# Delta stage: the squares of queries and keys from GpSimd to ScalarE, from the second pair of heads on

### What is the reference?

```python
q = _l2norm(_short_conv(x @ Wq, conv_q))   # per head; _short_conv ends in silu
k = _l2norm(_short_conv(x @ Wk, conv_k))
v = _short_conv(x @ Wv, conv_v)
g = -exp(A_log) * softplus(x @ Wf1 @ Wf2 + dt_bias)
def _l2norm(x):
    return x * rsqrt(sum(x * x, -1, keepdims=True) + 1e-06)
# then, token by token, with state S per head:
S = S * exp(g_t); kv = k_t @ S; upd = (v_t - kv) * b_t
S = S + outer(k_t, upd); o_t = (q_t @ S) * scale
```

### What was edited?

The four squares of each pair but the first are issued by ScalarE, as an activation with the function Square, in the same slots of part A, behind the slot's Silu. They wait for what they waited for on GpSimd, and count on a tally of ScalarE. GpSimd keeps the squares of the first pair, which signal a semaphore of their own.

```diff
         a_lin, b_kk, b_turned, b_zl, b_tl, c_turned, c_kt, c_rl, c_ul, c_ol, c_sl, c_nl, c_wl = tallies(
             "pe", a_lin=16, b_kk=2 * (LEVELS + 1), b_turned=2 * (LEVELS - 1), b_zl=2 * LEVELS, b_tl=2 * (LEVELS - 1), c_turned=PB, c_kt=PB, c_rl=PB * (NC_ - 1), c_ul=PB * NC_, c_ol=PB * OC,
             c_sl=PB * (NC_ - 1), c_nl=PB, c_wl=KC)
-        (a_took, a_silu, a_rs, a_abs, a_soft, a_ln, a_nega, a_dec, b_ts, b_zed, c_tt, c_kst, c_gs, c_u, c_o, c_sq, c_log, c_rs) = tallies(
-            "act", a_took=16, a_silu=6, a_rs=4, a_abs=PB, a_soft=PB, a_ln=PB, a_nega=2, a_dec=PB, b_ts=2 * (LEVELS - 1), b_zed=4 * (LEVELS - 1), c_tt=PB,
+        (a_took, a_silu, a_sq, a_rs, a_abs, a_soft, a_ln, a_nega, a_dec, b_ts, b_zed, c_tt, c_kst, c_gs, c_u, c_o, c_sq, c_log, c_rs) = tallies(
+            "act", a_took=16, a_silu=6, a_sq=4, a_rs=4, a_abs=PB, a_soft=PB, a_ln=PB, a_nega=2, a_dec=PB, b_ts=2 * (LEVELS - 1), b_zed=4 * (LEVELS - 1), c_tt=PB,
             c_kst=PB, c_gs=PB, c_u=PB * NC_, c_o=PB * OC, c_sq=PB, c_log=PB, c_rs=PB)
         a_conv, a_less, a_sp, a_nrm, a_nrm_k, b_init, b_m, b_got, b_tm, b_t2, c_r, c_s, c_nrm, c_add = tallies(
             "dve", a_conv=6 * TAPS, a_less=PB, a_sp=3 * PB, a_nrm=PB, a_nrm_k=PB, b_init=1, b_m=2 * LEVELS, b_got=2 * (LEVELS + 1), b_tm=2 * LEVELS, b_t2=2 * (LEVELS - 1), c_r=PB * (NC_ - 1),
             c_s=PB * (NC_ - 1), c_nrm=PB, c_add=KC)
-        a_sq, a_ks, b_kd, b_qd, b_dec, c_gate = tallies(
-            "pool", a_sq=4, a_ks=PB, b_kd=2 * (LEVELS + 1), b_qd=2 * (LEVELS + 1), b_dec=2 * LEVELS, c_gate=PB)
+        a_ks, b_kd, b_qd, b_dec, c_gate = tallies(
+            "pool", a_ks=PB, b_kd=2 * (LEVELS + 1), b_qd=2 * (LEVELS + 1), b_dec=2 * LEVELS, c_gate=PB)
         w_high = [Tally(signals(f"dl_w_high{m}")) for m in range(D_MATS)]
         w_low = [Tally(signals(f"dl_w_low{m}")) for m in range(D_MATS)]
         given["act"] += w_high
...
             given["dve" if m in SPLIT_LOW_DVE.values() else "pool"].append(tally)
         beta_lin, beta_got, beta_stored = signals("dl_beta_lin"), signals("dl_beta_got"), signals("dl_beta_stored")
         f1_lin, f1_high, f1_low = signals("dl_f1_lin"), signals("dl_f1_high"), signals("dl_f1_low")
-        beta_in = signals("dl_beta_in")
+        beta_in, first_squared = signals("dl_beta_in"), signals("dl_first_squared")
         f1_weight_high, f1_weight_low = signals("dl_f1_weight_high"), signals("dl_f1_weight_low")
         mask_in, cleared = signals("dl_mask_in"), signals("dl_cleared")
         first_turned, first_values = signals("dl_first_turned"), signals("dl_first_values")
...
                 elif e0 in (QS0, KS0):
                     n = e - QS0
                     width = HALF_T if e0 == QS0 else T
-                    pe.wait_ge(*a_sq.at(i, square_of(i, n)))
+                    pe.wait_ge(*(a_sq.at(i - 1, square_of(i, n)) if i else (first_squared, square_of(i, n))))
                     mm = nc.tensor.matmul(out[:, 0:width], ones, norm[:, n, 0:width], start=True, stop=True)
                 else:
                     pe.wait_ge(*a_silu.at(i, silu_of(i, V0 + b)))
...
                     act.wait_ge(*a_conv.at(i, conv_of(i, n)))
                     body = (yq, yk, vc)[m][:, b, :]
                     nc.scalar.activation(body, body, ACT.Silu).then_inc(a_silu.sem, 1)
+                if i and at in SQUARE:
+
+                    n = SQUARE.index(at)
+                    m, b = n // PB, n % PB
+                    act.wait_ge(*a_silu.at(i, silu_of(i, n)))
+                    if m == 0:
+                        act.wait_ge(*a_nrm.at(i - 1, b + 1))
+                    else:
+                        act.wait_ge(*a_nrm_k.at(i - 1, b + 1))
+                    nc.scalar.activation(norm[:, n, 0:(HALF_T, T)[m]], (yq, yk)[m][:, b, :], ACT.Square).then_inc(a_sq.sem, 1)
                 if at in softs:
                     b = softs.index(at)
                     act.wait_ge(*a_abs.at(i, b + 1))
...
                 if i == 1:
                     A(0, s + STEPS, k)
                 p = i % 2
-                split_low, squares, times_beta = of(i, SPLIT_LOW_POOL, SPLIT_LOW_POOL_FIRST), of(i, SQUARE, SQUARE_FIRST), of(i, TIMES_BETA, TIMES_BETA_FIRST)
+                split_low, squares, times_beta = of(i, SPLIT_LOW_POOL, SPLIT_LOW_POOL_FIRST), of(i, (), SQUARE_FIRST), of(i, TIMES_BETA, TIMES_BETA_FIRST)
                 if (s, k) in split_low:
                     m = split_low[s, k]
                     split(split_of(i, m), m)
...
                     m, b = n // PB, n % PB
                     body = (yq, yk)[m][:, b, :]
                     pool.wait_ge(*a_silu.at(i, silu_of(i, n)))
-                    if m == 0:
-                        pool.wait_ge(*a_nrm.at(i - 1, b + 1))
-                    else:
-                        pool.wait_ge(*a_nrm_k.at(i - 1, b + 1))
-                    nc.gpsimd.tensor_tensor(norm[:, n, 0:(HALF_T, T)[m]], body, body, ALU.mult).then_inc(a_sq.sem, 1)
+                    nc.gpsimd.tensor_tensor(norm[:, n, 0:(HALF_T, T)[m]], body, body, ALU.mult).then_inc(first_squared, 1)
                 if (s, k) in times_beta:
                     b = times_beta.index((s, k))
                     if b == 0:
```

### What did one profiled run look like?

The page is one execution under the profiler, slowest core; times in us unless marked ns, Lnnn a source line. Parts: engine busy times, 40 slices in busy tenths (PEclk is TensorE's granted clock), DMA queues, the critical chain, the costliest instruction groups (busy, mean ns, idle before and its releaser), DMA issues. The chain is left out here.

```text
span 896.0 us, 16154 instructions; the slowest of 8 cores (892.2 to 896.0 us)
## 1 busy us (share of the span) xinstructions
PE 836.8 (93%) x5002; PEld 692.3 (77%) x5002; DVE 618.3 (69%) x1315; ACT 590.1 (66%) x1344; POOL 500.7 (56%) x642
## 2 busy tenths in 40 slices
PE   7977999999989999996899999999999999999998
PEld 4436888888777888765788889888898888988777
DVE  4545556665665988679788897887978879765431
ACT  3955666667646666585776868768687686863642
POOL 0113555555415856236878687786877878776400
PEclk9979999999999999998999999999999999999999
DMA  7010455111023221061101002020020201000000
GB/s 235 0 43 36 134 195 184 48 48 48 1 85 71 72 71 48 11 196 47 54 25 54 1 24 68 24 67 1 25 67 25 66 2 36 1 13 1 1 1 12
DMA packets 20435, 48.04 MB, mean 54 GB/s; under 512 B 4704, under 2 KB 8288, under 8 KB 19456
## 3 DMA queue, kind: packets, MB, share of 16 engines
q1 hardware_dynamic: 20208, 46.89, 17.1%
q10 hardware_dynamic: 144, 0.13, 0.0%
HBM read 46.68 MB, written 0.33 MB: 52 GB/s over the span
## 5 line engine op out<-in xcount | busy, mean ns | idle before, releaser
L2262 POOL TENSOR_TENSOR dl_sides<-dl_sides,dl_dec 128x512 f32<-128x512 f32 x112 | 140.4, 1253 | 72.5 <-PE dl_k L1680 72.4
L1680 PE MATMUL dl_k<-dl_sides 128*128 128x128 f32 (+1 forms) x896 | 110.9, 276 | 2.2 <-POOL dl_sides L2262 1.2
L1680 PEld LDWEIGHTS dl_k<-dl_sides 128*128 128x128 f32 x896 | 107.5, 193 | 4.4 <-POOL dl_sides L2262 1.4
L826 POOL TENSOR_TENSOR att_prob<-att_prob,att_inv 128x128 f32<-128x128 f32 (+1 forms) x64 | 44.7, 720 | 84.4 <-DVE att_inv L857 84.4
L1638 PE MATMUL dl_a<-XN_part,dl_w_part 128*128 128x512 f32 (+2 forms) x360 | 79.0, 356 | 10.5 <-DVE dl_yq L2064 8.6
L1954 ACT ACTIVATE dl_z<-dl_t 64x128 f32<-64x128 f32 x192 | 52.1, 271 | 33.4 <-PE dl_t L1706 29.7
L1638 PEld LDWEIGHTS dl_a<-XN_part,dl_w_part 128*128 128x128 f32 x360 | 55.6, 191 | 20.8 <-DVE dl_yq L2064 10.2
L2143 DVE TENSOR_TENSOR dl_tm<-dl_tm,dl_t 128x256 f32<-128x256 f32 x112 | 46.6, 416 | 35.8 <-PE dl_t L1715 34.4
L1225 POOL TENSOR_TENSOR moe_up_part<-moe_up,moe_up_part 128x512 fp32r<-128x512 f32 x25 | 36.5, 1461 | 48.2 <-ACT moe_up_part L1165 48.2
L1706 PEld LDWEIGHTS dl_t<-dl_tm,dl_mt 128*128 128x128 f32 x384 | 47.8, 190 | 15.4 <-issue 11.2
L1706 PE MATMUL dl_t<-dl_tm,dl_mt 128*128 128x128 f32 x384 | 53.1, 280 | 4.4 <-ACT dl_ts L1941 3.8
(11 more groups left out here) (362 smaller groups left out, 2307.3 us busy)
## 6 DMA issues: line engine op xcount, KB each, us to landing
dw_proj<-in_delta_w SPq DMA_DIRECT2D x8, 1152.0 KB, 6.4
att_w<-in_attn_w SPq DMA_DIRECT2D x16, 512.0 KB, 4.5
moe_up<-in_ff_up SPq DMA_DIRECT2D x5, 1024.0 KB, 7.6
dl_beta<-beta_rows SPq DMA_DIRECT2D x16, 256.0 KB, 3.5
moe_down<-in_ff_down SPq DMA_DIRECT2D x5, 512.0 KB, 8.3
dw_out<-in_delta_w SPq DMA_DIRECT2D x8, 256.0 KB, 6.3
moe_share<-route_rows SPq DMA_DIRECT2D x8, 256.0 KB, 3.3
moe_up<-in_ff_up SPq DMA_DIRECT2D x1, 1280.0 KB, 8.8
```

Of the source, the lines that this page charges most:

```text
L826: nc.gpsimd.tensor_tensor(part, part, inv[:, u % 2, i:i + 1].broadcast_to([P, (i + 1) * P]), ALU.mult).then_inc(normed.sem, 1)
L1680: mm = nc.tensor.matmul(bank_k[b][:, c * CH:c * CH + reads * HALF], ks[p][:, at], second, start=True, stop=True)
L2262: nc.gpsimd.tensor_tensor(both, both, bcast(d.rearrange("p n two -> p two n"), 3, half), ALU.mult).then_inc(b_kd.sem, 1)
```

### What were the times without the change?

| | |
|---|---|
| time, median of 3 runs | 900.09 us (898.65 to 902.65) |
| the profiled execution, its own time | 897.85 us |
| its span, slowest core | 896.0 us (cores 892.2 to 896.0) |
| busy in the span | PE 93%, DVE 69%, ACT 66%, POOL 56% |
| granted TensorE clock, mean of the cores | 0.985 to 0.990 |
| the squares on POOL (L2226) | 16 of 128x512, median 1039 ns; 16 of 128x256, median 612 ns |
| squares on ACT elsewhere in the kernel (L165) | 128x512: 612 to 632 ns; 128x256: 417 ns |

### What did the forecast say?

TensorE was taken to set the pace in the delta stage from the second pair of heads on. The sum was 900.1 + 7 - 2 = 905 us; predicted 904.8 us, 8 times in 10 between 899.0 and 909.0.

### What happened to the run time?

Change in run time: +0.86%.

The change makes the kernel slower: the time against the kernel before has the ratio 1.0086, 95% interval [1.0062, 1.011]. With 898.7 us for the kernel before (six runs here) that is about 906 us, 7.7 us more. Here and in the experiments, executions in which one die ran at a lower clock are left out (two of six of the changed kernel, 951.86 and 962.41 us). The other four took 903.90, 904.07, 906.00 and 911.88 us; the last of them weighs on the ratio, as their median, 905.0 us, is only 6.3 us above 898.7. The profiled execution took 906.0 us; its slowest core, core 4, has a span of 904.2 us, the others 898.8 to 901.8 us.

The account below looks back on a forecast made before the run.

Parts of the forecast that it names:

- TensorE sets the pace and GpSimd has slack: Delta stage from the second pair on: TensorE, busy 38.41 of 40.00 us, sets the pace; shorter GpSimd work becomes longer waiting.
- The wide squares push dl_ts back by 1.2 us, the product by 1.0 us, 7 us in seven turns: Around the last Silu before ScalarE's table load: dl_ts 1.2 us later, TensorE's product L1706 about 1.0, 7 us for seven pairs.
- 2 us come back because later small waits absorb part of the gaps: After TensorE's delayed product: later small waits absorb gaps, so 2 us are taken back from the 7 us.
- VectorE gains at most 1 us by running less beside GpSimd: VectorE, once four squares a pair leave GpSimd: running less beside it gives at most 1 us over the whole kernel.
- The first two squares fall mostly into idle time: ScalarE, the first two of a pair's four moved squares: mostly in idle time; a narrow square is priced at 0.4 us.
- Square needs no table load of its own: ScalarE's Square activation behind a Silu: expected to need no extra table load, though no row showed it right after one.
- The strongest way to the other side: GpSimd's squares hold up VectorE's short operations and decay products, ScalarE's waits absorb the delay: 0.6 us a pair, about 896 us.

### Why was the prediction right, and where a term was wrong?

The forecast was 904.8 us between 899.0 and 909.0 us, slower; the ratio gives about 906 us. Part of the closeness is luck: the forecast started from 900.1 us for the kernel before, the median of three runs, and over six it was 898.7 us. What it forecast is 5 us more (its sum gives 905.1 us), and 7.7 us were measured by the ratio, 6.3 us on a core with nearly the same clock in both traces. The main cause of the measured outcome: two wide squares of the keys on ScalarE stand right ahead of its table load, hold back the copy dl_ts that TensorE needs next, and open a gap of 0.76 us a turn on the engine that sets the pace. With these two squares moved alone the kernel had the ratio 1.0082; with all four on ScalarE but the two wide ones a few slots earlier, where ScalarE sat idle for 4.07 us in the kernel before, it had 0.9982.

- *TensorE sets the pace and GpSimd has slack.* Right. GpSimd lost 25.9 us of busy time, and its decay products waited 33.8 us longer for TensorE. A kernel without any of these squares had turns 0.20 us shorter than before.
- *The wide squares push dl_ts back by 1.2 us, the product by 1.0 us, 7 us in seven turns.* The mechanism and the result were right, the first size a bit large: the table load and dl_ts came 1.04 us later, since back-to-back activations start 0.52 us apart though each shows 0.62 us, and the product came 0.92 us later behind the one ahead of it. The turn grew by 0.97 us with these two squares alone, that is 6.8 us in seven turns.
- *2 us come back because later small waits absorb part of the gaps.* This is the step that failed. Next to nothing was absorbed: dl_ts came 1.04 us later, and with the two wide squares alone on ScalarE 0.97 us of it stayed in every turn. What came back, 0.17 to 0.21 us a turn (1.2 to 1.5 us in all), came from somewhere else.
- *VectorE gains at most 1 us by running less beside GpSimd.* Mis-sized, and left out of the forecast's sum: moving the queries' squares alone shortened the turn by 0.21 us, 1.5 us in seven. In the kernel before, a copy of 128x1024 on VectorE overlaps GpSimd's narrow square and takes 850 ns in the median, against 682 ns without it; the copy of the state stands behind it, and TensorE waits 0.30 us for that. The 0.17 us of the copy is most of the 0.21 us. All six kernels measured agree with the overlap as the reason: median 846 to 850 ns in the two with the queries' squares on GpSimd from the second pair on, 682 to 684 ns in the four without. So the forecast took 2 us off for the wrong reason where 1.2 us came off (0.17 us in each of seven turns), and its 5 us stand against 5.6 us by the turns (0.80 us in each of seven), 6.0 us if the first of them counts with the 1.15 us that it grew by.
- *The first two squares fall mostly into idle time.* Right: the wait of TensorE's weight loads for the copy dl_u, behind the first square, grew from 0.26 to 0.56 us, but its next wait, for the state, went from 0.30 us to nothing, and the turn with only these two on ScalarE was the shorter one.
- *Square needs no table load of its own.* Right: both traces have the same number of table loads, nine of them for Ln and Exp (L1933 before, L1943 after), and the wide squares took 618 to 627 ns. The Trainium skill, ScalarE: Activation LUTs, section What ACT_TABLE_LOAD costs, gives 1283 ns for the load and about 1380 ns more for a drain. The trace agrees with the first (1283 ns) and not with the second here: the activation behind the load starts 0.02 us after its end (721.37 against 720.07 + 1.28). From the start of the square ahead of the load to that of the copy behind it are 721.37 - 719.43 = 1.94 us, where two activations without a load between them start 0.52 us apart, so a load costs 1.42 us in this place, and the measurement decides.
- *The strongest way to the other side* (GpSimd holds up VectorE, 896 us) had a true core: it is worth 0.2 us a turn, not 0.6 us, and with the keys' squares out of the critical slots the time does end on that side, at a ratio of 0.9982.

### What carries over to other kernels?

Moving work to an engine with a lower busy share is decided by the slot, not by the share: look at which instruction of the engine the pace-setting engine awaits next, and whether the row ahead of it is already without a gap. A table load makes such a place tight, as everything issued ahead of it is added to the 1.4 us that the load costs there; the same two squares were free some 13 us earlier, right behind the Silu of the same data. Where the work is periodic, measure one turn by an instruction that comes once a turn: it resolved 0.1 us where the whole time was uncertain by 4 us.

### What did the runs show that was not expected?

VectorE's copy of 128x1024 in fp32 took 850 ns in the median beside GpSimd's product of two inputs that was already running, and 682 ns without it. The traces also show how this grows with the overlap. The first of the eight copies in the kernel before, core 0, which is the longest:

```profile
422.78 0.61 POOL L2226 TENSOR_TENSOR dl_norm<-dl_yq 128x256 f32<-128x256 f32 x1
422.92 1.02 DVE L2128 COPY dl_tm<-mats 128x1024 f32<-128x1024 f32 x1
```

Here 0.47 us of GpSimd's square were left when the copy started, and the copy took 1.02 us, 0.34 us longer than alone; in a later turn, with 0.30 us left of such a square, it took 0.85 us, 0.17 us longer. The other way round, in the kernel without squares, core 0:

```profile
697.30 0.68 DVE L2138 COPY dl_tm<-mats 128x1024 f32<-128x1024 f32 x1
697.48 1.66 POOL L2268 TENSOR_TENSOR dl_sides<-dl_sides,dl_dec 128x512 f32<-128x512 f32 x1 [0.45 <-PE dl_k L1680]
```

The product started 0.18 us after the copy, with 0.50 us of it left. The copy still took 0.68 us, and the product 1.66 us. In the kernel before such a product took 1.76 us with 0.61 us of the copy left, and 1.30 us as the next one with no copy beside it; with the queries' squares alone moved it took 1.34 us with 0.18 us left. So in these rows the one that starts second gives way, and takes longer by what the first had left less 0.13 to 0.15 us. The Trainium skill, GPSIMD Engine Reference, section Specifications, says that GpSimd shares its SBUF interfaces with VectorE and meets contention when VectorE runs in a 2-port performance mode or reads two SBUF inputs. The copy reads one input; that it is slowed fits the first of the two conditions, but no run here shows in which mode it ran.
